# Two chained cross-attention blocks: a second transpose of the first context, operand waits in parts, a new order of all engines, and idle products in eight gaps of the tail

## The diff under test

- The first context is transposed a second time (`transpose_first`) into a bank of its own. VectorE makes the wide copy from that bank without waiting for ScalarE, and ScalarE makes `xk` of group 0 before `kn_hi`.
- `scores` waits for keys and queries by pairs of heads instead of for all 16 at once; `attend` waits for values and probabilities in two halves.
- All engines get a new order of their work, and the bank tables follow it. VectorE takes 26 of the copies out of banks of keys, values and probabilities (22 before), ScalarE 54 (58 before). The first exp table load of ScalarE goes from its first place to behind the first value copies.
- `keep_warm` in the tail: 15 idle products in eight gaps (7 in five before); at the start 2 instead of 4.

```diff
+X_AT = [(1, 1), (6, 1), (2, 7), (3, 6)]
+CTX_AT = [(2, 0), (4, 1), (5, 5), (6, 4)]
+XF_AT = [(0, 1), (4, 10), (2, 21), (0, 21)]
...
+FIRST_AT = (3, 0)
...
-KEYS_ON_ACT = [0, 1, 3, 4, 6, 8, 9, 7, 5, 14, 12, 13, 15, 10, 11, 18, 24, 17, 26, 27, 28, 23, 19, 29, 30, 25, 31]
-KEYS_ON_DVE = [2, 16, 20, 22, 21]
-VALUES_ON_ACT = [0, 1, 8, 12, 11, 4, 13, 9, 6, 5, 3, 16, 30, 20, 24, 17, 19, 27, 28, 31]
-VALUES_ON_DVE = [2, 14, 7, 10, 15, 22, 21, 23, 18, 26, 25, 29]
-PROBS_ON_ACT = [0, 1, 3, 5, 6, 7, 8, 9, 10, 14, 15]
-PROBS_ON_DVE = [2, 4, 11, 13, 12]
-ATTENDED = [1, 0, 3, 2, 5, 4, 6, 7]
+KEYS_ON_ACT = [0, 2, 1, 6, 7, 4, 8, 12, 10, 5, 11, 13, 15, 14, 26, 18, 27, 20, 19, 21, 22, 23, 31]
+KEYS_ON_DVE = [3, 9, 16, 25, 28, 30, 29, 17, 24]
+VALUES_ON_ACT = [0, 6, 1, 9, 2, 10, 4, 11, 5, 7, 14, 13, 15, 16, 23, 24, 27, 30, 17, 26, 28]
+VALUES_ON_DVE = [8, 3, 12, 31, 19, 21, 20, 18, 22, 25, 29]
+PROBS_ON_ACT = [2, 1, 4, 5, 6, 9, 8, 10, 13, 15]
+PROBS_ON_DVE = [0, 3, 7, 11, 12, 14]
+ATTENDED = [0, 1, 2, 3, 4, 5, 6, 7]
...
         def kn_low_half(engine, g):
-            engine.wait_ge(kn_steps[g], 2)
+            if g == 0:
+                engine.wait_ge(first_wide, 1)
+            engine.wait_ge(kn_steps[g], 2 if g else 1)
             engine.tensor_tensor(kn_lo[:, g, :], kn32[:, g % 2, :], kn_hi[:, g, :].bitcast(F32), ALU.subtract).then_inc(kn_steps[g], 1)
...
-            store(1); store(0); store(3); store(4); store(2)
+            store(1); store(0); store(4); store(3); store(2)
...
+            def transpose_first(freed):
+
+                to, done = place(FIRST_AT, freed)
+                for j in range(NJ):
+                    last = transpose(to[:, j * P:(j + 1) * P], cn_tok[:, 0, j, :], ident[:])
                 last.then_inc(done, 1)
 
...
-                            pe.wait_ge(kn_steps[0], 3)
+                            pe.wait_ge(kn_steps[0], 2)
...
-                all_out(pe, k_out, range(g * HP, (g + 1) * HP))
                 for hp in range(HP):
+                    if hp % 2 == 0:
+                        all_out(pe, k_out, (g * HP + hp // 2, g * HP + (HP + hp) // 2))
                     for par in range(2):
...
             def attend(t, freed):
 
                 to, done = place(ATTEND_AT[t], freed)
-                all_out(pe, v_out, range(4 * t, 4 * t + 4))
-                all_out(pe, p_out, range(2 * t, 2 * t + 2))
                 for hp in range(HP):
+                    if hp % (HP // 2) == 0:
+                        n = 2 * hp // HP
+                        all_out(pe, v_out, (4 * t + n, 4 * t + 2 + n))
+                        all_out(pe, p_out, (2 * t + n,))
                     for par in range(2):
                         last = mm(half(to, par)[:, 0:D], probT[:, t % 2, hp, par * SEQ:(par + 1) * SEQ],
...
-            warm_up(); prep_m(0, None); prep_m(1, None); transpose_ctx(0, None); prep_m(2, None)
-            keep_warm(4, KEYS_AT[0], None); keys(0, 0, None); prep_m(4, None); prep_m(3, None)
-            transpose_ctx(1, None); keys(0, 2, m_out(0)); keys(0, 1, m_out(2)); keys(0, 3, ctx_out(0))
...
-            project_ctx(2, down_out(4)); transpose_cross(3, cross_exps_out(3)); transpose_cross(2, f_out(4))
-            keep_warm(3, H4_AT[2], cross_exps_out(2)); cross_up(2, cross_exps_out(2))
-            cross_up(3, cross_exps_out(4)); transpose_cross(4, cross_out(1)); transpose_c(0, cross_out(0))
-            keep_warm(1, CD_AT[2], cross_probs_out(3)); cross_down(2, cross_probs_out(3))
-            cross_up(4, cross_probs_out(2)); cross_down(3, xf_out(3)); transpose_c(1, xf_out(2))
-            cross_down(4, h4_out(2)); self_scores(0, cross_probs_out(4)); self_scores(1, h4_out(3))
-            keep_warm(1, CN_AT[3], c_out(0)); transpose_c(3, c_out(0)); keep_warm(1, CN_AT[2], h4_out(4))
-            transpose_c(2, h4_out(4)); transpose_c(4, cross_out(2)); self_scores(3, c_out(1))
-            transpose_self(0, cross_out(3)); transpose_self(1, cross_out(4)); self_scores(4, self_exps_out(0))
-            self_scores(2, c_out(3)); transpose_self(3, self_exps_out(1)); self_attend(1, c_out(4))
-            self_attend(0, c_out(2)); self_attend(3, self_probs_out(0)); transpose_self(4, self_exps_out(3))
-            transpose_self(2, self_probs_out(1)); keep_warm(1, OUT_AT[4], self_exps_out(4))
-            self_attend(4, self_exps_out(4)); self_attend(2, self_probs_out(3))
...
+            warm_up(); prep_m(0, None); prep_m(1, None); transpose_ctx(0, None); transpose_first(None)
+            prep_m(2, None); keep_warm(2, KEYS_AT[0], None); keys(0, 0, None); prep_m(3, None); prep_m(4, None)
+            project_ctx(0, m_out(0)); keys(0, 2, first_out()); transpose_ctx(1, m_out(2)); keys(0, 3, ctx_out(0))
+            keys(0, 1, k_out(0)); transpose_x(0, m_out(1)); prep_v(0, xf_out(0), m_out(4))
...
+            cross_scores(2, down_out(3)); cross_scores(3, gelu_out(9)); transpose_f(4, h4_out(1))
+            cross_down(0, h4_out(0)); project_ctx(2, f_out(3)); cross_scores(4, f_out(2))
+            project_ctx(3, down_out(4)); keep_warm(3, CPT_AT[2], f_out(4)); transpose_cross(2, f_out(4))
+            transpose_cross(3, cross_exps_out(3)); keep_warm(2, H4_AT[3], cross_exps_out(2))
+            cross_up(3, cross_exps_out(2)); cross_up(2, cross_exps_out(4)); keep_warm(1, CPT_AT[4], cross_out(1))
+            transpose_cross(4, cross_out(1)); transpose_c(1, cross_out(0)); cross_down(3, cross_probs_out(2))
+            transpose_c(0, xf_out(2)); cross_down(2, xf_out(3)); cross_up(4, cross_probs_out(3))
+            self_scores(1, h4_out(3)); self_scores(0, h4_out(2)); cross_down(4, cross_probs_out(4))
+            keep_warm(4, CN_AT[3], c_out(1)); transpose_c(3, c_out(1)); transpose_c(2, c_out(0))
+            keep_warm(1, CN_AT[4], cross_out(3)); transpose_c(4, cross_out(3)); transpose_self(1, h4_out(4))
+            transpose_self(0, cross_out(2)); keep_warm(1, SELF_AT[4], cross_out(4)); self_scores(4, cross_out(4))
+            self_scores(2, self_exps_out(0)); self_scores(3, self_exps_out(1)); keep_warm(1, OUT_AT[1], c_out(2))
+            self_attend(1, c_out(2)); self_attend(0, c_out(4)); transpose_self(3, c_out(3))
+            transpose_self(4, self_probs_out(0)); keep_warm(2, OUT_AT[4], self_probs_out(1))
+            self_attend(4, self_probs_out(1)); transpose_self(2, self_exps_out(4)); self_attend(3, self_exps_out(3))
+            self_attend(2, self_exps_out(2))
...
-                    act.wait_ge(kn_steps[g - 2], 3)
+                    act.wait_ge(kn_steps[g - 2], 3 if g > 2 else 2)
...
             def context_in(g):
                 act.wait_ge(cols_loaded, 16)
                 from_ = to_read(act, CTX_AT[g])
-                if g == 0:
-                    act.wait_ge(kn_steps[g], 2)
                 activation(xk[:, g, :], from_[:, 0:GT], ACT.Identity, bias=col(XB), scale=col(XG)).then_inc(xk_ready[g], 1)
...
-            exp_table(); w_high_part(0); keys_in(0); w_high_part(2); scale_bias(); w_high_part(1); context_in(0)
-            values_in(0); keys_out(0, 0); w_high_part(4); context_in(1); w_high_part(3); keys_in(1); keys_out(0, 1)
-            queries_in(0); keys_out(0, 3); values_in(1); queries_in(1); keys_out(0, 4); keys_out(0, 6)
...
-            self_probs(4); self_probs(2)
+            w_high_part(0); context_in(0); keys_in(0); w_high_part(1); scale_bias(); w_high_part(2); values_in(0)
...
+            keys_out(0, 5); keys_out(1, 3); v_high_half(1, 1); keys_out(1, 5); context_in(2); keys_out(1, 7)
+            context_in(3); keys_out(1, 6); values_out(0); keys_in(3); values_in(3); keys_in(2); exp_table()
+            values_out(6); values_out(1); values_in(2); values_out(9); values_out(2); values_out(10); values_out(4)
+            exps(1); values_out(11); exps(0); values_out(5); values_out(7); values_out(14); queries_in(2)
...
             def first_keys_in():
-                dve.wait_ge(kn_steps[0], 1)
-                b, _ = CTX_AT[0]
-                nc.vector.tensor_scalar(kn32[:, 0, :], bank[b][:, 0:GT], col(KG), col(KB), ALU.mult, ALU.add).then_inc(kn_steps[0], 1)
+                dve.wait_ge(cols_loaded, 16)
+                from_ = to_read(dve, FIRST_AT)
+                nc.vector.tensor_scalar(kn32[:, 0, :], from_[:, 0:GT], col(KG), col(KB), ALU.mult, ALU.add).then_inc(first_wide, 1)
 
...
-            clear(xf); ctx_statistics(0); ctx_aggregate(0); bound_values(); normalise_ctx(dve, 0); ctx_statistics(1)
-            w_low_part(0); first_keys_in(); ctx_aggregate(1); kn_low_half(dve, 0); w_low_part(2); x_statistics(0)
...
+            clear(xf); ctx_statistics(0); ctx_aggregate(0); normalise_ctx(dve, 0); bound_values(); w_low_part(0)
+            first_keys_in(); ctx_statistics(1); kn_low_half(dve, 0); ctx_aggregate(1); x_statistics(0)
+            w_low_part(2); x_aggregate(0); x_statistics(1); normalise_ctx(dve, 1); x_aggregate(1); w_low_part(1)
```

(104 more changed lines are left out.)

162 lines of the change are left out of this document (51 added, 111 removed).

## The computation

```python
def _L0_xattn_ref(q, k, v, ...):
    qn, kn, vn = _ln(q, ...), _ln(k, ...), _ln(v, ...)
    qh = jnp.einsum('btd,hed->bhte', qn, Wq)      # 16 heads of 64
    kh = jnp.einsum('btd,hed->bhte', kn, Wk)
    vh = jnp.einsum('btd,hed->bhte', vn, Wv)
    attn = jnp.einsum('bhte,bhse->bhts', qh, kh) + rel_bias[idx]
    p = jax.nn.softmax(attn / scale, axis=-1)
    out = jnp.einsum('bhts,bhse->bhte', p, vh)
    x = q + out.transpose(0, 2, 1, 3).reshape(B, T, H * HS) @ fc_w.T + fc_b
    h = _ln(x, ln2_g, ln2_b)
    return x + jax.nn.gelu(h @ W1.T + b1, approximate=False) @ W2.T + b2

def _L1_xattn_ref(input_features, query_feature, ...):
    norm_X, norm_F_L = _layernorm(input_features, ...), _layernorm(query_feature, ...)
    attended = _attention(norm_F_L, norm_X, norm_X, scale)
    h = jax.nn.gelu(attended @ fc1_w.T + fc1_b, approximate=False)
    cross_attended = h @ fc2_w.T + fc2_b
    norm_cross = _layernorm(cross_attended, ...)
    self_attended = _attention(norm_cross, norm_cross, norm_cross, scale)
    return norm_F_L + gamma2 * (cross_attended + gamma1 * self_attended)

x = _L0_xattn_ref(x, ctx_1024, ctx_1024, ...)
x = _L1_xattn_ref(ctx_1024, x, ...)
```

## Where the time went without the edit

| | |
|---|---|
| time, median of 3 | 138.27 us (137.16 to 138.62) |
| profiled execution's own time | 137.66 us |
| its span, slowest core (core 7) | 136.0 us |
| spans of the other seven cores | 134.4 to 135.2 us |
| mean granted clock of core 7 | 0.970 |
| mean granted clock of the other cores | 0.983 to 0.987 |
| busy on core 7: TensorE, VectorE, ScalarE, GpSimd | 92%, 79%, 67%, 46% |
| chain that ended last | PE 61%, DVE 15%, issue 10%, ACT 7%, DMA 3% |

### Profiler output for the unedited kernel

How to read it: one execution, slowest core, us unless ns; L and a number is a source line. 1 busy time by engine, 2 the same in 40 slices (tenths; PEclk the granted TensorE clock), 3 DMA queues, 4 the chain that set the end, 5 groups by cost and what they waited for, 6 DMA issues and landing times.

```text
span 136.0 us, 4980 instructions; the slowest of 8 cores (134.4 to 136.0 us)
## 1 busy us (share of the span) xinstructions
PE 125.7 (92%) x1647; PEld 107.8 (79%) x1647; DVE 107.9 (79%) x292; ACT 91.3 (67%) x194; POOL 62.2 (46%) x86
## 2 busy tenths in 40 slices
PE   5889999999999999898999989999999999797990
PEld 5779999966569999797885668898689998684790
DVE  3488989989898979967969999259975877958662
ACT  3179878995798497525513697970389999869520
POOL 2225353607802520049656600949242446669850
PEclk9999999999999999999999999999999999869868
DMA  2899910000000000000000000000000000000013
GB/s 64 236 278 321 309 48 0 5 5 0 5 2 5 2 0 2 5 5 1 5 0 5 2 0 5 0 5 0 0 0 5 5 0 5 0 0 2 5 44 113
DMA packets 3290, 5.08 MB, mean 37 GB/s; under 512 B 445, under 2 KB 1986, under 8 KB 3266
## 3 DMA queue, kind: packets, MB, share of 16 engines
q1 hardware_dynamic: 3122, 4.50, 11.2%
q10 hardware_dynamic: 144, 0.26, 0.6%
HBM read 4.24 MB, written 0.52 MB: 35 GB/s over the span
## 4 chain that ended last, share of the span: by engine, by line
PE 61%; DVE 15%; issue 10%; ACT 7%; DMA 3%; DVEq 1%; POOL 1%; ACTq 0%; POOLq 0%
PE bank L670 13%; PE bank L706 9%; PE bank L655 8%; PE bank L727 5%; PE bank L685 5%; PE bank L696 5%; ACT kbuf L988 3%; DMA xcs<-in_xc 3%; DVE stats L1193 3%; PE bank L853 2%; PE bank L823 2%; PE bank L762 2%; DVE w_lo L1148 1%; DVE w_max L1159 1%; PE bank L745 1%
## 5 line engine op out<-in xcount | busy, mean ns | idle before, releaser
L996 ACT ACTIVATE vbuf<-bank 128x512 f32<-128x512 f32 x20 | 11.4, 605 | 12.7 <-PE bank L670 12.7
L988 ACT ACTIVATE kbuf<-bank 128x512 f32<-128x512 f32 x27 | 15.5, 610 | 3.2 <-PE bank L655 3.0
L425 POOL TENSOR_TENSOR prob<-prob,b_mx 128x1024 f32<-128x1024 f32 x6 | 11.4, 1902 | 12.8 <-DVE b_mx L1270 12.8
L706 PEld LDWEIGHTS bank<-vbuf,probT 128*64 128x64 f32 x256 | 14.2, 137 | 1.0 <-issue 0.4
L706 PE MATMUL bank<-vbuf,probT 128*64 128x128 f32 x256 | 14.9, 273 | 0.0
L670 PE MATMUL bank<-vfc_lo,vn_hi 128*64 128x512 f16 x64 | 12.4, 383 | 0.0
L670 PE MATMUL bank<-vfc_hi,vn_lo 128*64 128x512 f16 x64 | 12.3, 379 | 0.0
L670 PE MATMUL bank<-vfc_hi,vn_hi 128*64 128x512 f16 x64 | 12.3, 379 | 0.0
L1467 POOL TENSOR_TENSOR z_rs<-z_mv,neg_half 128x2 f32<-128x2 f32 x8 | 5.8, 741 | 12.4 <-DVE z_mv L1199 12.4
L1000 ACT ACTIVATE prob<-prob 128x1024 f32<-128x1024 f32 x8 | 8.5, 1067 | 3.8 <-DVE prob L425 2.3
L1006 ACT ACTIVATE probT<-bank 128x512 f32<-128x512 f32 x11 | 6.4, 602 | 6.9 <-PE bank L696 6.8
(11 more groups left out here) (177 smaller groups left out, 370.3 us busy)
## 6 DMA issues: line engine op xcount, KB each, us to landing
hid<-in_heads_vf SPq DMA_DIRECT2D x1, 1024.0 KB, 9.1
hid<-in_heads_kq SPq DMA_DIRECT2D x3, 256.0 KB, 5.7
xcs<-in_xc SPq DMA_DIRECT2D x4, 128.0 KB, 4.9
xcs<-in_xc SPq DMA_DIRECT2D x2, 256.0 KB, 9.9
rows<-in_rows SPq DMA_DIRECT2D x1, 512.0 KB, 10.6
ffn<-in_ffn SPq DMA_DIRECT2D x1, 512.0 KB, 11.2
out<-hid SPq DMA_DIRECT2D x3, 128.0 KB, 2.2
hid<-in_heads_kq ACTq DMA_DIRECT2D x1, 256.0 KB, 3.8
```

The source lines that it names most:

```text
L425: engine.tensor_tensor(prob[:, t % PROBS], prob[:, t % PROBS], b_mx[:, t, :].unsqueeze(2).to_broadcast((P, H, SEQ)), ALU.subtract).then_in ...
L706: last = mm(half(to, par)[:, 0:D], probT[:, t % 2, hp, par * SEQ:(par + 1) * SEQ], vbuf[:, (2 * t + par) % VRING, hp, :], start=(hp == 0), ...
L988: activation(kbuf[:, g % 2, 2 * hp:2 * hp + 2, :], from_.rearrange("p (a t) -> p a t", a=2), ACT.Copy).then_inc(k_evac_act, 1)
L996: activation(vbuf[:, s % VRING, n * HP // 2:(n + 1) * HP // 2, :], by_head(from_), ACT.Copy).then_inc(v_evac_act, 1)
```

## Measured

Faster: a run takes 1.4% less time than it did.

The changed kernel takes 135.59 us (135.53 to 135.96, 6 runs) against 138.07 us (136.39 to 138.62, 6 runs). The ratio is 0.9864, with a 95% interval of 0.983 to 0.9899: faster by 1.4%. The profiled execution took 135.56 us; its spans are 132.7 to 133.7 us.

What follows compares the result with a forecast made beforehand. TensorE was taken to bound the kernel from about 10 us to the tail. Gains of 0.5 us (middle), 0.1 us (start) and 0.9 us (tail) sum to 1.5 us, thus 136.8 us, range 135.0 to 139.2 us.

Steps and rivals of the forecast that it cites:

- 0.5 us in the middle: Middle: waits in parts let `scores` and `attend` begin sooner, but a late copy still ends the group; 0.5 us gained.
- 0.1 us at the start: Start: TensorE waits 0.41 us for `kn_lo`; second transpose frees the wide copy from ScalarE but lengthens TensorE's queue; 0.1 us gained.
- 0.9 us in the tail: Tail: more idle products and a shorter order should give back 0.9 us lost to the lowered clock.
- a little: Middle: four more copies on VectorE and one table load behind ScalarE's first work cost a little of the 0.5 us.
- the 2.15 us of clock: Tail, core 7: two windows lose 2.15 us of clock, some 0.5 to 1 us of it on the chain.

## Afterwards

### Why the prediction was right, and which steps of it missed

The kernel became faster by 1.4% (135.59 us against 138.07 us; 136.8 us had been forecast from gains of 0.5 us in the middle, 0.1 us at the start and 0.9 us in the tail). The direction and the two places of the gain were right. Both large terms were about half of what was measured. The middle, from `prep_v` to the last `ffn_down_part(4)`, fell from 98.47 to 97.45 us on the median core. The tail, from there to VectorE's last copy into the output tile, fell from 20.77 to 19.00 us on the worst core. The two are not of one core, so they do not add up to the change of the time.

**The main cause is that `scores` and `attend` wait for their operands in parts.** Put alone into the kernel before, these waits gave 135.87 us, a ratio of 0.9821 (0.9762 to 0.988), and TensorE's middle fell from 98.47 to 96.23 us. Taken out of the changed kernel, its middle grew from 97.45 to 99.03 us and its time from 135.59 to 137.29 us. In the kernel before, the gaps that these waits can close directly stand ahead of `scores` (1.3 us); the two were not tried apart.

**The first step that missed is the 0.5 us counted for it.** The prediction took a third of the 1.55 us of TensorE's idle time in 45 to 90 us, on the ground that a late copy would end the group anyhow. It hardly did: with waits in parts alone, TensorE's idle time in 48 us of the middle fell from 1.91 to 0.03 us, and in the whole middle from 2.10 to 0.19 us. In a stage where one engine is busy for 97% of the time, nearly all of the idle time was to be had, not a third of it. The gaps ahead of `scores` were not all that closed: 0.3 us ahead of `ffn_up`, which waited for a bank that VectorE had yet to copy out, went with them.

**The new order of the middle was not free.** The prediction let four copies more on VectorE and the exp table load in a later place cost "a little". With waits in parts in both, the middle is 97.45 us in the new order and 96.23 us in the old. The largest single piece of these 1.2 us is one stop of TensorE (0.35 to 0.90 us, 0.63 us on the median core) in the second group of scores, behind 47 of its 64 records (two for each product). With `values(1)` moved ahead of that group the stop was gone, the middle took 96.72 us, 0.73 us less, and the kernel 134.93 us. The remaining 0.5 us are no idle time, which is then 0.16 us in the new order and 0.19 us in the old: the same 1396 records of products are longer in sum, and why stays open. The four copies and the table load weren't tried alone; no wait of TensorE on them shows in the middle of the trace.

**The tail: right in cause, half in size, and won in two ways.** The prediction held that of the 2.15 us of clock that the slowest core lost, only 0.5 to 1 us lay on the chain, and counted 0.9 us. That step missed: the worst core's tail gave 1.77 us. On the median core it gave 0.26 us (19.23 to 18.97 us), but the slowest core sets the time. Ten idle products more in the kernel before gave 138.07 to 136.99 us by themselves, with a tail of 19.04 us on the worst core. In the changed kernel, going back to the 7 idle products of before cost only 0.47 us, and the worst tail was 19.66 us, not 20.77 us: the new order mostly spares the slowest core a second fall of the clock even without them (a mean clock of 0.975 or less, as on a core that falls twice, at 1 of 32 cores against 21 of 96 before). Once there are enough idle products the order adds nothing that can be seen, as with waits in parts and 17 of them the old order has a tail of 18.98 us on the worst core. The granted clock of core 0 from 126 to 128 us was 0.50, the lower of its two levels, behind two stretches of 2 us with 1.33 and 1.50 us busy, and 1.00 once these had 1.99 and 1.60 us. The Trainium skill, page "TensorE: Matmul & The Clock Gate", section "Part 1: The HAM clock gate (the "warmup" mystery)", says that the clock's gate follows how busy the engine has been, and that the slow clock is the default which activity lifts. The traces agree in direction, but not core by core, as the last section shows.

**The start: 0.1 us by the table, and by luck.** `prep_v` begins at 14.28 us instead of 14.39 us, and from core to core at 13.82 to 14.61 us. Counted from the start of the first transpose it comes later than before, at 7.36 us instead of 7.23 us. The step that missed is that the second transpose would bring `kn_lo` sooner: the first product with it began 2.61 to 2.79 us behind the start of the first transpose (2.37 to 2.55 us before). VectorE's wide copy was free of ScalarE, as meant. But in VectorE's new order two statistics of the next context stand between it and `kn_lo`: on core 1 the wide copy ended at 8.94 us and `kn_lo` began at 9.25 us, while ScalarE's `kn_hi` had been done at 8.78 us. The second transpose wasn't tried alone.

**The sum.** In the old order and without the second transpose, waits in parts and 17 idle products gave 134.99 us, 0.60 us less than the whole change. The change won by these two of its four parts, and the other two together gave 0.60 us of it back.

### What to carry to other kernels

Where a group of products on the engine that bounds the kernel needs many operands, wait for each just ahead of the product that reads it, and take the whole of that engine's idle time in that stage as what may be gained: here 1.9 of 2.1 us came back, a third of which stood ahead of other products than the group. Then look again at short steps with very many small instructions: a reorder that looks free can bring the engine to a place in its stream too early and buy a stop that no wait explains. Idle products in a tail are an insurance: here eight more cost about 0.5 us on a core whose clock would have held, and ten more saved 1.7 us on the one that sets the time in the old order; in the new order, which was less exposed, eight saved 0.66 us.

### What the runs showed of the hardware

- A stop of 0.35 to 0.90 us without a releaser, in the second of two groups of 32 small products (64 records each) that began 2.04 us apart (28.23 against 26.19 us on core 1). With one group of `values` more between them (29.11 against 26.28 us, core 0) it was gone. The kernel before has its groups 3.2 us apart (24.43 and 27.67 us, core 0) and shows none.
- That stop belongs to a place in TensorE's stream. Counted over products, weight loads and waits, it comes behind 699 records on all eight cores of the changed kernel, and behind 699 again where whole waits put four records fewer ahead of it, so that it stood behind 49 records of the group and not 47. In that run three cores show one more stop (0.28 to 0.56 us near 43.7 us), 513 records further on. The Trainium skill, page "Runtime: NRT & Kernel Launch", section "Instruction fetch mechanics", says that a sequencer fetches its instructions in blocks of 16 KiB, 256 instructions, through a DMA queue of its own while it runs the block before, and that this is mostly hidden. The page of the profile after shows that queue (14 packets, 0.23 MB, so 16 KB each), and the traces agree with the blocks: 513 is within one record of two of them. However long the stop was, it ended 1.19 to 1.53 us behind the landing of one packet of that queue (24 cores, in the changed kernel as it is, with 7 idle products and with whole waits). The kernel before passes the same place 2.07 to 2.57 us behind that landing. With one `values` moved ahead of the group it passes the place 1.29 to 1.58 us behind, with no stop of more than 0.14 us. This points to a wait for the fetch, and to two dense groups as what brings TensorE there too early; no run changed the fetch alone.
- The same order and the same load let the clock fall on one core and not on another: in one execution of the changed kernel with 7 idle products, 1.18 us busy in 114 to 116 us was followed by 0.50 on core 2 and by 1.00 on core 1, and the tails took 19.5 and 18.5 us.
- At half clock back-to-back work takes twice as long, but a single record does not: the records of idle products (two for each) start 112 ns apart at the full clock and 213 ns apart at half of it, while one record grows from 275 to 421 ns (kernel before, core 7).
- The end of the span is no measure of the tail: from VectorE's last copy to the end of the span, the cores of one execution took 2.68 to 3.98 us (kernel before with 17 idle products).
